# Two-layer transformer, one core: the second layer's iterations regrouped into four double slots, with other banks for them

## The diff under test

Iterations 36 to 63 run `pair_step` in place of `short_step`; iteration 35 and those from 64 on stay. A double slot holds transposed scores, scores, weighted sums, transposed scores, scores, and then the full-size work of both slots. The programs of VectorE and ScalarE are put in a matching order, and the results made in these iterations take their banks from a new table. GpSimd and the DMA queue keep their programs.

```diff
+PAIR_BANKS = {"mB": 0, "q0": 2, "o0": 0, "o1": 1, "q1": 2, "mA": 0, "oT": 1, "V": 2, "TA": 0, "out": 1}
@@ bank_number
+            if name in PAIR_BANKS and SHORT < j + (-1 if name == "V" else MADE_AFTER[name]) < JOBS:
+                return PAIR_BANKS[name]
@@ TensorE
+            def pair_step(i):
+                for p in range(SLOTS // 2):
+                    scores_t(i - 1, 2 * p)
+                    scores(i, 2 * p)
+                    if p == 0:
+                        pv(i - 2, 3)
+                    else:
+                        pv(i - 1, p - 1)
+                    scores_t(i - 1, 2 * p + 1)
+                    scores(i, 2 * p + 1)
+                    if p == 0:
+                        max_turn(i - 1, 1)
+                        if on(i + 1):
+                            project_qk(i + 1, 0)
+                    if p == 1:
+                        o_turn(i - 2)
+                        if on(i + 1):
+                            project_qk(i + 1, 1)
+                    if p == 2:
+                        max_turn(i, 0)
+                        turn_attn(i - 2)
+                        if on(i + 1):
+                            project_v(i + 1)
+                    if p == 3:
+                        if on(i + 2):
+                            turnA(i + 2)
+                        project_out(i - 2)
@@ VectorE
+            def pair_step(i):
+                add_res(i - 3)
+                maxima(i, 0)
+                if on(i + 1):
+                    norm_lowA(i + 1)
+                maxima(i, 1)
+                sumsB(i - 3)
+                moments(i - 3, 1, n.msB, False)
+                maxima(i, 2)
+                if on(i + 1):
+                    qk1_lower(i + 1, 0)
+                maxima(i, 3)
+                norm_o(i - 2)
+                maxima(i, 4)
+                if on(i + 1):
+                    qk1_lower(i + 1, 1)
+                maxima(i, 5)
+                attn_low(i - 2)
+                maxima(i, 6)
+                gainB(i - 3)
+                maxima(i, 7)
@@ ScalarE
+            def pair_step(i):
+                exps(i - 1, 0)
+                take_o(i - 2, 3)
+                exps(i - 1, 1)
+                take_m(i - 1, 1)
+                if on(i - 4, 1):
+                    scale_row(i - 4)
+                exps(i - 1, 2)
+                if on(i + 1):
+                    qk1_higher(i + 1, 0)
+                take_o(i - 1, 0)
+                exps(i - 1, 3)
+                exps(i - 1, 4)
+                if on(i + 1):
+                    qk1_higher(i + 1, 1)
+                take_o(i - 1, 1)
+                exps(i - 1, 5)
+                take_m(i, 0)
+                attn_high(i - 2)
+                exps(i - 1, 6)
+                take_o(i - 1, 2)
+                if on(i + 1):
+                    take_v(i + 1)
+                exps(i - 1, 7)
+                if on(i + 2):
+                    affineA(i + 2)
+                    norm_highA(i + 2)
@@ each of the three engines
-            for i in range(SHORT, LAST_ITERATION + 1):
+            short_step(SHORT)
+            for i in range(SHORT + 1, JOBS):
+                pair_step(i)
+            for i in range(JOBS, LAST_ITERATION + 1):
                 short_step(i)
```

## What the kernel has to compute

```python
def _L1_cond_ref(hidden, w, ...):
    h = _sln(hidden, w, ...)                     # layer norm, gain and shift from w
    qkv = (h @ Wqkv.T + bqkv).reshape(B, N, num_heads, hd, 3)
    q, k, v = ...                                # each (B, heads, N, hd)
    energy = jnp.einsum('bhqd,bhkd->bhqk', q, k)
    att = jax.nn.softmax(energy, axis=-1) / D ** 0.5
    out = jnp.einsum('bhqk,bhkd->bhqd', att, v)
    out = jnp.moveaxis(out, 1, 2).reshape(B, N, D)
    h1 = out @ Wp.T + bp + hidden
    return _sln(h1, w, ...) + h1
```

## Baseline

| | |
|---|---|
| time, median of 3 | 1821.05 us (1820.72 to 1821.67) |
| profiled execution, its own time | 1818.08 us |
| its span | 1816.3 us |
| TensorE busy (matmul) | 1768.9 us, 97% |
| VectorE busy | 1392.3 us, 77% |
| ScalarE busy | 1326.2 us, 73% |
| GpSimd busy | 442.9 us, 24% |
| mean granted TensorE clock | 0.988 of full |
| chain that ended last | TensorE 94%, VectorE 3% |

### One profiled run, no edit

The page is one execution under the profiler, slowest core; times in us unless marked ns, Lnnn a source line. Parts: engine busy times, 40 slices in busy tenths (PEclk is TensorE's granted clock), DMA queues, the critical chain, the costliest instruction groups (busy, mean ns, idle before and its releaser), DMA issues.

```text
span 1816.3 us, 45205 instructions
## 1 busy us (share of the span) xinstructions
PE 1768.9 (97%) x17232; PEld 1456.5 (80%) x17232; DVE 1392.3 (77%) x2529; ACT 1326.2 (73%) x2125; POOL 442.9 (24%) x387
## 2 busy tenths in 40 slices
PE   6799999999999999999999999999999999999996
PEld 6578888888888888888888888888777777777774
DVE  6787777777777777777777777666888888888886
ACT  3577777677767777777777677766878887878775
POOL 1313232323232323233332322100111111111112
PEclk9889999999999999999999999999999999999998
DMA  6522222222232223232222233222455555555452
GB/s 181 156 80 83 95 83 89 88 96 83 92 92 93 88 87 103 78 94 89 94 81 91 89 96 111 61 93 95 141 150 142 148 143 145 145 145 145 142 145 80
DMA packets 133591, 196.59 MB, mean 108 GB/s; under 512 B 21569, under 2 KB 57953, under 8 KB 132994
## 3 DMA queue, kind: packets, MB, share of 16 engines
q1 hardware_dynamic: 131858, 191.73, 35.4%
q10 hardware_dynamic: 1520, 1.97, 0.4%
HBM read 49.86 MB, written 25.23 MB: 41 GB/s over the span
## 4 chain that ended last, share of the span: by engine, by line
PE 94%; DVE 3%; issue 1%; DMA 1%; ACT 1%; POOL 0%; ACTq 0%; SPq 0%; POOLq 0%; DVEq 0%
PE d_banks L289 20%; PE d_banks L290 16%; PE d_banks L291 16%; PE o_bank L375 14%; PE s_pair L343 12%; PE d_banks L295 9%; PE t_pair L364 6%; DVE mx L740 1%; DMA x_in<-in_x 0%; ACT probs L1240 0%; DVE atl L865 0%; DVE qk_hl L891 0%; DVE qk_hl L900 0%; DMA stack<-qk_hl 0%; ACTq L1221 0%
## 5 line engine op out<-in xcount | busy, mean ns | idle before, releaser
L740 DVE TENSOR_REDUCE mx<-s_pair 128x4 f32<-128x1024 f32 x508 | 620.9, 1222 | 205.5 <-PE s_pair L343 201.4
L1240 ACT ACTIVATE probs<-t_pair 128x1024 f32<-128x1024 f32 x508 | 522.1, 1028 | 260.3 <-PE t_pair L364 254.1
L289 PE MATMUL d_banks<-nbh,wh 128*128 128x256 f32 x1024 | 299.0, 292 | 0.7 <-DVE qk_hl L900 0.7
L290 PE MATMUL d_banks<-nbh,wl 128*128 128x256 f32 x1024 | 288.0, 281 | 0.0
L291 PE MATMUL d_banks<-nbl,wh 128*128 128x256 f32 x1024 | 286.9, 280 | 0.0
L375 PE MATMUL o_bank<-probs,val 128*17 128x256 f32 x4096 | 274.0, 385 | 2.6 <-ACT probs L1240 2.6
L343 PE MATMUL s_pair<-stack 48*128 48x256 f32 x2032 | 257.8, 332 | 14.2 <-DVE mx L740 12.8
L343 PEld LDWEIGHTS s_pair<-stack 48*128 48x128 f32 x2032 | 152.8, 186 | 92.5 <-issue 34.8
L289 PEld LDWEIGHTS d_banks<-nbh,wh 128*128 128x128 f32 x1024 | 192.6, 188 | 32.8 <-issue 28.5
L364 PE MATMUL t_pair<-stack 49*128 49x256 f32 x2032 | 203.6, 278 | 0.7 <-ACT probs L1240 0.5
L290 PEld LDWEIGHTS d_banks<-nbh,wl 128*128 128x128 f32 x1024 | 192.7, 188 | 0.0
(11 more groups left out here) (142 smaller groups left out, 3758.0 us busy)
## 6 DMA issues: line engine op xcount, KB each, us to landing
stack<-qk_hl SPq DMA_DIRECT2D x753, 128.0 KB, 2.8
qk_sw<-qk SPq DMA_DIRECT2D x256, 64.0 KB, 2.0
x_in<-in_x SPq DMA_DIRECT2D x32, 256.0 KB, 3.2
x_res<-in_x SPq DMA_DIRECT2D x32, 256.0 KB, 2.6
mid<-x_rowed SPq DMA_DIRECT2D x32, 256.0 KB, 2.4
mid_n<-x_nrm SPq DMA_DIRECT2D x32, 256.0 KB, 3.3
x_in<-mid_n SPq DMA_DIRECT2D x32, 256.0 KB, 5.7
x_res<-mid SPq DMA_DIRECT2D x32, 256.0 KB, 5.1
```

The lines of the kernel that those rows point to most:

```text
L289: mm(o, ah, bh, start=start and k == 0, stop=False, skip_group_check=True)
L290: mm(o, al, bh, start=False, stop=False, skip_group_check=True)
L740: V.tensor_reduce(mx[:, half, :, s::HALF].rearrange("p q c -> p c q"), pair[:, :, :].rearrange("p c (q k) -> p c q k", q=TT), AX_X, ALU.ma ...
L1240: A(probs[:, g % 2, :, h:h + 2, :].rearrange("p k j q -> p j k q"), pair[:, :, :].rearrange("p c (k q) -> p c k q", k=TT), ACT.Exp, scale= ...
```

## Timing with the edit

New time over old: 1.0152, so slower.

The changed kernel takes 1849.0 us (median of four, 1846.6 to 1850.3) against 1820.9 us: the ratio is 1.0152, 95% interval 1.0136 to 1.0168, so 28 us slower.

The account below looks back on a forecast made before the run. TensorE was taken to bound the kernel: 0.55 to 0.95 us of waits plus 0.1 to 0.2 us of late starts, less 0.4 to 0.5 us saved, net about 0.4 us times 28, or 11 us: 1832 us, range 1820 to 1848.

Parts of the forecast that it names:

- Saved switches between full-size and small work: TensorE, four times per iteration: going from weighted sums to full-size work and back to scores is removed, saving 0.4 to 0.5 us.
- The bare wait for the maxima: TensorE idles before a double slot's next scores until VectorE has read the one bank pair: 0.55 to 0.95 us per iteration.
- the shorter case: Scores right behind transposed scores end 0.1 us sooner, so each of the four waits is 0.14 us, not 0.24 us.
- Other work of VectorE and ScalarE: Residual adding and projection splitting between maxima or exponentials start TensorE's work late: an estimated 0.1 to 0.2 us per iteration.
- strongest way to the other side: Wait at most 0.1 us, other engines hide their work, switches return 0.3 us per iteration: 1812 us; chance of faster 0.14.

## Looking back

### Why the prediction was wrong in size

The prediction said slower, by waits for the maxima in a double slot, 1832 us with a range of 1820 to 1848; measured were 1849.0 us. The direction and the main mechanism held, and the size did not: 11 us were forecast and 28 us came.

**The main cause.** There is one pair of banks for scores, and the new order leaves TensorE only weighted sums and transposed scores to do between two scores of a double slot, 1.66 us, where the maxima need 1.72 us or more. The second scores of each double slot therefore wait for VectorE. With the maxima cut to half their input in these iterations the changed kernel took 1819.7 us instead of 1849.0, all of the loss, while the same cut in the kernel before saved only 4 us, 1820.6 to 1816.6. Both runs leave out half of the maximum, so they price the maxima's length and are no better kernel.

Point by point, per iteration (18.31 us before, 19.25 us after, 0.94 us more):

- *Saved switches between full-size and small work, 0.4 to 0.5 us.* Too small: about 0.75 us was saved. The prediction took one small transpose's 0.24 us to the next scores less 0.12 us as the most that each switch could give. Four transposes were followed by scores after 0.58 us before and by a projection after 0.41 us now, 0.17 us less; with halved maxima, where nothing held TensorE, the small transpose was followed by its projection after 0.03 us. All that is listed below adds up to 1.69 us against 0.94 us of growth, which leaves the 0.75 us.
- *The bare wait for the maxima, four times 0.14 to 0.24 us, 0.55 to 0.95 us.* Too large. The scores came 0.06 to 0.14 us late in three double slots; the second one's lateness with VectorE's moments moved out of the way is 0.07 us (0.41 against 0.34 us). That is 0.40 us, and some 0.07 us of it is VectorE still adding the residual in the first double slot. Scores behind transposed scores reach the maxima in 0.44 to 0.54 us and not 0.61 us, the shorter case that the prediction had named.
- *Missing: what follows a scores group that waited.* Its weights could not be loaded ahead, and the next group starts 0.43 instead of 0.33 us behind it, four times: 0.41 us.
- *Other work of VectorE and ScalarE, 0.1 to 0.2 us. This is the step that failed.* It is about 0.88 us, in four parts. (1) 0.31 us: VectorE's moments make the second double slot's scores late; moving only them away gave 0.32 us per iteration back. (2) 0.25 us: bank 2 takes both query and key projections and then the value projection, and is not free in time; the value projection in another bank gave 0.25 us back. (3) 0.19 us: the transposed scores of the third double slot wait for exponentials that ScalarE starts late, behind a copy that waits for TensorE's own transposes; this wait was gone with halved exponentials. (4) 0.13 us: the first projection waits for VectorE's split of the normalized input and starts 0.16 us behind the small transpose, where 0.03 us was enough with halved maxima; this is read from the rows and not tested alone. The prediction had named the residual and the bank in words, and put a guess where it could have followed VectorE's and ScalarE's order through the double slots.

0.40 + 0.41 + 0.88 us less the 0.75 us saved make 0.94 us, and 27 of these iterations lasted 25.4 us longer. The saved 0.75 us is what is left over in this sum, so the sum is no proof of it; the distances above support it. That the prediction missed by 17 us and not by more is luck: it undersized the saving as well as the cost. Some 4 us of the 28 are not in the iterations but in the last job, where the profiled execution had a lower clock (last section).

Part (1) can be followed further. The moments end with `msb`, an operation on 128x2 elements that took 0.60 us here, beside an addition of GpSimd, and 0.17 us in the kernel before. An estimate from the rows: at 0.17 us it would have ended at 1418.94, and the scores that the next maxima read were there at 1418.96 (their start at 1418.52 and the usual 0.44 us). So nearly all of the 0.31 us is VectorE held up beside GpSimd, and not too much work on VectorE. No run moved GpSimd's addition alone; with halved exponentials `msb` took 0.38 us, 0.22 us less, and the scores came 0.20 us sooner.

The prediction's *strongest way to the other side*, a wait of 0.1 us or less and 0.3 us of switches left over, did not come. Only two of the four bare waits were below 0.1 us (0.06 us, and 0.07 us for the second one without the moments), and the other engines did not hide their work. A variant that filled the gap with the transposes of each double slot had no wait for maxima left and still took 1836.9 us, as its switches came back and the projections then waited for VectorE's results. Halved exponentials saved 21 us, but not by the wait in the first double slot, which stayed at 0.47 us between transposed scores and scores: they shortened parts (1), (2) and (3).

### What to carry to other kernels

Grouping small matmuls to save switches shortens the distance between two uses of one PSUM pair. Before doing it, take the distance from the rows (write, read by the other engine, next write) and compare it with what is left in between; here 0.06 to 0.14 us was missing, four times an iteration, and together with the tail behind each wait (0.81 us in all) that used up the 0.75 us that the grouping saved. Then follow the reading engines' own programs through the tightest stretch: their side work, harmless when spread over eight slots, lands on the path when two reads come close together, and here it made about half of the cost.

### What the runs showed of the hardware

A small VectorE operation that began beside a GpSimd addition ended with it. `msb` (128x2 elements, a `TENSOR_SCALAR`) took 0.17 us in the kernel before and with the moments moved, and 0.60 us in the changed kernel: it began at 1418.77, while GpSimd's addition ran from 1418.07 to 1419.34, and ended at 1419.37. With halved exponentials it took 0.38 us and ended at 1414.15, when a GpSimd addition ended at 1414.13; with the transposes in the gap it took 0.82 us. With halved maxima it began 0.07 us ahead of GpSimd's addition and took 0.17 us. The Trainium skill, "SBUF — State Buffer", section "Terms", says that VectorE and GpSimd arbitrate for one pair of ports, which is held for a whole instruction and blocks the loser. The trace agrees for this operation: each end of the longer ones lies 0.02 to 0.03 us behind GpSimd's.

TensorE's clock fell in the last job of the changed kernel's profiled execution. The windows view of it (busy us of each engine, granted clock, DMA share, GB/s):

```profile
1800.00:1805.00 5.00, 3.80 (x45) 1.95 (x37) 4.26 (x8) 3.36 (x7) 2.22 (x2) 1.00 0.23 78
1805.00:1810.00 5.00, 3.19 (x28) 2.37 (x32) 2.73 (x5) 2.12 (x3) 0.94 (x2) 0.74 0.54 154
1810.00:1815.00 5.00, 5.00 (x41) 3.09 (x37) 2.73 (x4) 2.86 (x6) 0.00 (x0) 0.50 0.00 1
```

The granted clock was 0.50 there, the lower of its two levels (1.2 of 2.4 GHz), after TensorE had been busy for 3.80 and then 3.19 of 5 us, and the job's maxima spread over 18.50 us instead of 14.67. Job 63 has no next projection to fill its double slots. With the moments moved the same job was at full clock throughout and took 14.47 us; with the value projection in another bank the profiled execution had the drop again (18.44 us), and the four times of that kernel lie in two pairs 6 us apart. This fits a drop in some executions and not in others; in how many of the changed kernel's timed ones it came no trace shows. The 2.9 us at the start lie where the two kernels are the same: the granted clock of 50 to 100 us was 0.80 before and 0.76 after, and the run with halved maxima showed 0.76 there as well.
